# Rows sorted into slots by a product with a place matrix in the last FFN, and the third batch's experts moved behind the attention

**Profile.** One profiled execution on the slowest core, in us unless ns is written; L12 is line 12 of the kernel. 1 busy time (PEld: TensorE's weight loads), 2 busy tenths in 40 slices (PEclk: granted clock), 3 DMA queues, 4 the chain that ended last, 5 costly groups with the idle time before them and its releaser, 6 DMA issues.

```text
span 1588.9 us, 42465 instructions
## 1 busy us (share of the span) xinstructions
PE 1459.0 (92%) x18264; PEld 955.1 (60%) x18264; DVE 1041.9 (66%) x2187; ACT 894.9 (56%) x1697; POOL 270.7 (17%) x295
## 2 busy tenths in 40 slices
PE   6588989999999999999999999999999999999441
PEld 6587884556666656556666565666665556666341
DVE  6655845888655578886566788756668876556501
ACT  3334636665666656666666666666666666666120
POOL 3216452103000030120000402100003030000354
PEclk9699999999999999999999999999999999999665
DMA  7402112101000010010001111100011111000112
GB/s 233 165 26 62 43 51 61 25 17 47 15 15 16 15 52 22 23 41 15 15 15 32 41 29 38 39 15 15 14 36 38 28 31 32 15 15 2 36 55 56
DMA packets 46027, 61.18 MB, mean 39 GB/s; under 512 B 6916, under 2 KB 33953, under 8 KB 45713
## 3 DMA queue, kind: packets, MB, share of 16 engines
q1 hardware_dynamic: 36208, 39.57, 8.9%
q0 software_dynamic: 9632, 18.91, 4.3%
HBM read 23.83 MB, written 20.97 MB: 28 GB/s over the span
## 4 chain that ended last, share of the span: by engine, by line
PE 83%; DMA 5%; POOL 4%; issue 3%; DVE 3%; ACT 1%; SPq 0%; POOLq 0%; ACTq 0%; DVEq 0%
PE bank L841 28%; PE bank L849 28%; PE bank L767 6%; PE bank L782 4%; PE bank L772 4%; PE bank L979 3%; POOL xslots L500 3%; PE bank L975 3%; PE bank L312 2%; PE bank L323 2%; PE bank L936 1%; DMA slots_sb<-xslots 1%; DMA yslots<-xhat_r 1%; DMA w_sb<-in_w 1%; PE bank L619 1%
## 5 line engine op out<-in xcount | busy, mean ns | idle before, releaser
L878 ACT ACTIVATE prob<-bank,nmx 128x1024 f32<-128x1024 f32 x512 | 565.6, 1109 | 372.4 <-DVE nmx L869 372.4
L869 DVE TENSOR_REDUCE nmx<-bank 128x1 f32<-128x1024 f32 x512 | 603.2, 1220 | 224.0 <-PE bank L841 223.3
L849 PE MATMUL bank<-prob,vsc 64*64 64x512 f32 x4096 | 668.3, 591 | 0.1
L841 PE MATMUL bank<-q,k 64*64 64x512 f32 x2048 | 500.8, 592 | 3.9 <-ACT prob L878 3.1
L841 PE MATMUL bank<-q,ks 64*64 64x512 f32 x2048 | 450.0, 591 | 0.0
L849 PEld LDWEIGHTS bank<-prob,vsc 64*64 64x64 f32 x4096 | 236.2, 133 | 144.1 <-issue 106.1
L767 PE MATMUL bank<-xT,wqkv_sb 64*64 64x512 f32 x992 | 254.3, 589 | 0.0
L1336 POOL DMA_INDIRECT yg<-yslots,row_ring x80 | 80.1, 1001 | 808.3 <-PE bank L841 621.1
L841 PEld LDWEIGHTS bank<-q,ks 64*64 64x64 f32 x2048 | 129.0, 133 | 79.3 <-issue 41.3
L841 PEld LDWEIGHTS bank<-q,k 64*64 64x64 f32 x2048 | 133.6, 132 | 69.3 <-issue 45.5
L782 PEld LDWEIGHTS bank<-wl_sb,ctxT 64*64 64x64 f32 x1984 | 109.8, 133 | 47.7 <-PE bank L782 29.4
(11 more groups left out here) (215 smaller groups left out, 1563.7 us busy)
## 6 DMA issues: line engine op xcount, KB each, us to landing
ks<-k SPq DMA_DIRECT2D x64, 256.0 KB, 3.7
slots_sb<-xslots SPq DMA_DIRECT2D x8, 640.0 KB, 4.8
yslots<-slots_sb SPq DMA_DIRECT2D x8, 640.0 KB, 3.9
xslots<-xhat_r POOLq DMA_DIRECT2D x5, 512.0 KB, 8.0
yslots<-xhat_r POOLq DMA_DIRECT2D x5, 512.0 KB, 13.2
w_sb<-in_w SPq DMA_DIRECT2D x1, 2048.0 KB, 9.1
wqkv_sb<-in_wqkv SPq DMA_DIRECT2D x1, 2048.0 KB, 18.7
xslots<-xhat_r,row_s POOLq DMA_INDIRECT x128, 2.2
```

What stands on the lines that cost most here:

```text
L841: ins = nc.tensor.matmul(bank[rows(c), SC[h][n], :], kk[r, cols(2 * j + c, HD)], qst[pi % 2][r, cols(n, HALF)], start=True, stop=True)
L849: ins = nc.tensor.matmul(bank[rows(h), CX[n], :], vsc[s][rows(r), rows(h)], prob[g % 3][h][rows(r), cols(n, HALF)], start=(j == 0 and firs ...
L869: nc.vector.tensor_reduce(nmx[:, 2 * s + h:2 * s + h + 1], bank[:, SC[h][0]:SC[h][0] + 2, :], mybir.AxisListType.XY, ALU.max, negate=True) ...
L878: nc.scalar.activation(prob[g % 3][h][:].rearrange("p (n c) -> p n c", c=HALF), bank[:, SC[h][0]:SC[h][0] + 2, :], ACT.Exp, bias=nmx[:, 2 ...
```

**Old kernel.**

| engine | busy, us | share of the span |
|---|---|---|
| PE | 1459.0 | 92% |
| PE weight loads | 955.1 | 60% |
| DVE | 1041.9 | 66% |
| ACT | 894.9 | 56% |
| POOL | 270.7 | 17% |

**Computes.**

```python
capacity = int(T / E * CAP_FACTOR)          # 1024 / 8 * 1.25 = 160 rows for each of 8 experts
probs = jax.nn.softmax(x @ Wr, axis=-1)
topk_probs, topk_experts = jax.lax.top_k(probs, K)      # K = 2
pos_all = jnp.cumsum(onehot, axis=1) - onehot
keep = pos < capacity
buf = buf.at[e_flat, b_idx, pos_c].add(x_rep * keep[..., None])
h = jax.nn.relu(jnp.einsum('ebnc,ech->ebnh', buf, W1) + b1)
y = jnp.einsum('ebnh,ehc->ebnc', h, W2) + b2
y_tok = y[e_flat, b_idx, pos_c] * keep[..., None] * p_flat[..., None]
out = y_tok.reshape(B, T, K, C).sum(axis=2)
```

**Modification.** The chunks of slots, experts and answers are left out of batch 3's steps (`chunks_of` returns early), so that the second FFN of batch 2 stops there at its routing, its scatter and the load of its slots. Its experts run behind the loop, in `experts_tensor(pe, B, last_norm_tensor, ...)`; between them stand the norm's transposes (behind expert 2's `up` and expert 1's `down`), the logits (one expert later) and the places (behind expert 5) of batch 3. Its store is followed by all 16 gathers.

Batch 3's rows are no longer scattered through DRAM. DVE builds for each of 8 tiles a matrix `oh` of 128 rows by 1280 slots with a one where the row goes, and PE multiplies: `xsT` = rows transposed times `oh`. The rows are split into two float32r parts (`xh_hi`, `xh_lo`, on POOL), and both parts are multiplied and added, so six products for each tile, in three banks. The last gather is ordered by halves of the batch, and each half is combined and stored by itself.

```diff
@@ chunks_of
+            if b == B - 1:
+                return out
             for i in range(3):
                 out[33 + i] = ("slots", i)
@@ c_tensor, behind the loop
             pe.wait_ge(g_free, len(CHUNK))
+            slots_tensor(pe, B, 0)
             for n in range(2):
                 out_tensor(pe, NPAIRS - 1, n, PJ[n])
@@ c_sync
-                if s == 63:
+                if s == 63 and b < B - 1:
@@ new
+        SPREAD = [(0, 0, 4), (1, 4, 8), (5, 8, ST)]
+        def split_last(p):
+            for h in range(2):
+                hold(p, ln_xhat, T * 2 * B + 4 * h + 4)
+                t = slice(4 * h, 4 * h + 4)
+                nc.gpsimd.tensor_copy(xh_hi[:, t, :], xhat_r[:, t, :]).then_inc(t_hi, 1)
+                p.wait_ge(t_hi, h + 1)
+                nc.gpsimd.tensor_tensor(xh_lo[:, t, :], xhat_r[:, t, :], xh_hi[:, t, :].bitcast(F32), ALU.subtract).then_inc(t_lo, 1)
+        def spread_vector(v, step, m, b):
+            v.wait_ge(f_pos, m + 1)
...
+            for t in range(T):
+                nc.vector.tensor_tensor(oh_t[t][:], slot_no[:].unsqueeze(1).to_broadcast([P, E, CAP]),
+                                        place[:, t, :].unsqueeze(2).to_broadcast([P, E, CAP]), ALU.is_equal).then_inc(t_oh, 1)
...
+        def spread_tensor(pe, m):
+            pe.wait_ge(t_lo, 2)
+            for t in range(T):
+                pe.wait_ge(t_oh, t + 1)
+                for bk, lo, hi in SPREAD:
+                    for part in (xh_hi, xh_lo):
+                        ins = nc.tensor.matmul(bank[:, bk, 0:(hi - lo) * P], part[:, t, :],
+                                               oh_t[t][:].rearrange("p e c -> p (e c)")[:, lo * P:hi * P],
+                                               start=(t == 0 and part is xh_hi), stop=(t == T - 1 and part is xh_lo))
+                    if t == T - 1:
+                        ins.then_inc(f_str, 1)
+        def gather_last(p):
+            hold(p, f_idx, B + 1)
+            hold(p, g_comb, 2 * T * B)
+            hold(p, f_st, 16 * (B + 2))
+            for h in range(2):
+                for t in range(4 * h, 4 * h + 4):
+                    for k in range(2):
...
@@ sync
             c_sync(sp)
-            hold(sp, g_st, 16 * B)
-            load_slots(sp, B, B - 1)
+            store_slots(sp, B, B - 2)
             hold(sp, g_comb, 2 * T * B)
             store_out(sp, B - 2)
-            store_slots(sp, B, B - 1)
-            hold(sp, f_comb, 2 * T * (B + 1))
-            store_out(sp, B - 1)
+            store_slots(sp, B + 1, B - 1)
+            for h in range(2):
+                hold(sp, f_comb, 2 * T * B + T * (h + 1))
...
@@ gpsimd
             c_gpsimd(p)
-            scatter(p, B)
-            c_gather(p, B, [1])
-            hold(p, g_comb, 2 * T * B)
-            gather(p, step, B, B - 1)
+            split_last(p)
+            c_gather(p, B, range(2))
+            gather_last(p)
@@ vector
             norms_vector(v, step, [(2 * B, B - 1, xhat_r)])
-            route_vector(v, step, B, B - 1)
+            choose_vector(v, step, B)
+            spread_vector(v, step, B, B - 1)
             for k in range(2):
                 f_combine_vector(v, step, B, k, range(T))
-            combine_vector(v, step, B, B - 1)
+            combine_last(v)
@@ tensor
             c_tensor(pe)
-            ln_tensor(pe, 2 * B, xhat_r, LN_ROUTE)
-            logits_tensor(pe, B, 2 * B)
-            positions(pe, B)
-            slots_tensor(pe, B, THIRD_A)
-            experts_tensor(pe, B, lambda e: None, (c_res, 2 * NPAIRS))
+            experts_tensor(pe, B, last_norm_tensor(pe), (c_res, 2 * NPAIRS))
+            spread_tensor(pe, B)
+            experts_tensor(pe, B + 1, lambda e: None)
```

More of the change, by code:

```diff
@@ L394, in behind_scalar @@
             if with_experts:
-                slots_scalar(a, m - 1, third)
+                slots_scalar(a, m - 1, TR)
                 experts_scalar(a, m - 1, beside)
@@ L399, in behind_scalar, with slots_scalar, experts_scalar @@
                     beside(e)
-        def slots_scalar(a, m, third):
-            for i, (bk, lo, hi) in enumerate(TR[:2] + [(third, *TR[2][1:])]):
+        def slots_scalar(a, m, places):
+            for i, (bk, lo, hi) in enumerate(places):
                 a.wait_ge(f_str, 3 * m + i + 1)
                 nc.scalar.activation(xsT[:, lo * P:hi * P], bank[:, bk, 0:(hi - lo) * P], ACT.Copy).then_inc(f_xs, 1)
-        def experts_scalar(a, m, beside):
+        def experts_scalar(a, m, beside, kept_st=None):
             def hidden(e):
@@ L431, in experts_scalar, with choose_vector @@
                                      ACT.Copy).then_inc(f_ys, 1)
-        def route_vector(v, step, m, b):
+        def choose_vector(v, step, m):
             v.wait_ge(f_lg, m + 1)
@@ L454, in route_vector @@
             nc.vector.tensor_tensor(chosen[:], oh[:, 0], oh[:, 1], ALU.add).then_inc(f_m, 1)
+        def route_vector(v, step, m, b):
+            choose_vector(v, step, m)
             v.wait_ge(f_pos, m + 1)
@@ new lines, in last_norm_tensor, with beside, last_norm_scalar @@
+        def last_norm_tensor(pe):
+            def beside(e):
+                if e == 2:
+                    ln_tensor(pe, 2 * B, xhat_r, LN_ROUTE)
+                if e == 3:
+                    logits_tensor(pe, B, 2 * B)
+                if e == 6:
+                    positions(pe, B)
+            return beside
+        def last_norm_scalar(a):
+            def beside(e):
+                if e == 2:
+                    ln_scalar(a, 2 * B, xT_r, LN_ROUTE)
+                if e == 3:
+                    probs_scalar(a, B)
+            return beside
@@ new lines, in combine_last @@
+        def combine_last(v):
+            for h in range(2):
+                v.wait_ge(f_ga[h], 16 * T * B)
+                for k in range(2):
+                    if k == 1:
+                        v.wait_ge(f_comb, 2 * T * B + T * h + 4)
+                    for t in range(4 * h, 4 * h + 4):
+                        c = k * T + t
+                        nc.vector.scalar_tensor_tensor(out=row_of(B - 1, t), in0=yg[:, k, t, :], scalar=wtok_ring[:, B - 1, c:c + 1],
+                                                       in1=row_of(B - 1, t), op0=ALU.mult, op1=ALU.add).then_inc(f_comb, 1)
@@ L1359, in bass_hybrid @@
+        stage_t.close()
         block = keep.enter_context(nc.Block())
@@ L1407, in _ @@
             step.done(nc.gpsimd.iota(rev[:], [[-1, E]], base=E, channel_multiplier=0, allow_small_or_imprecise_dtypes=True))
+            step.done(nc.gpsimd.iota(slot_no[:], [[1, CAP]], base=1, channel_multiplier=0, allow_small_or_imprecise_dtypes=True))
             step.done(nc.gpsimd.iota(rowbase[:], [[SLOTS, B], [CAP, E]], base=0, channel_multiplier=0,
```

50 lines of the change are left out of this document (41 added, 9 removed).

**Forecast.** PE bounds the loop to about 1470 us; behind it runs a single chain of 105.2 us. Span 1588.9 - 19.0 - (105.2 - 89.5) = 1554.2, forecast time 1555 us; likeliest 1551 to 1559, range 1550 to 1566.

**After the run.** The edit saved 1.8% of the run time.

Over the runs beside each other the changed kernel takes 1561.09 us (median of 8, 1560.36 to 1561.73), the kernel before 1589.8 us: a ratio of 0.9819, interval 0.9808 to 0.9829, 28.7 us or 1.8% less. A second set of five runs gave 1560.34 us and 0.9808 (0.9795 to 0.9821). The forecast was 1555 us with a likeliest range of 1551 to 1559. So the direction and the outer range (1550 to 1566) held; the forecast itself missed by 6 us, and the time lies 2 us above the likeliest range. Both parts of the gain came, each smaller than forecast: the loop's 17.4 us for 19.0, the stretch behind it 12.5 for 15.7, and 0.8 more came from an earlier start of the loop.

A forecast was written before the change was run, and what follows sets the result against it.

The forecast's parts named there:

- The 23 steps: Loop steps of batch 3 that lose their chunks: from 117.1 us to about 103.1, 14.0 saved.
- the expert phase of 21.3: Full-clock PE phase behind the loop, from a batch's `up(0)` to its store, taken as 21.3 us without insertions.
- the net 0.6: Loop's end: 1.2 us saved by two lost answer chunks, against 0.6 for ten transposes ahead of the last output.
- X: End of stage C's last residual addition, 1483.7 us before; forecast 19.0 us earlier, at 1464.7.
- The loop's part: Loop without 30 chunks: sum 19.6 us saved, +0.6 for transposes, so its end comes 19.0 us earlier.
- 0.5 us for whatever slows the half of `xhat_r`: Norm behind the loop: 0.5 us, bounds 0 and 2, for the half overlapping the split on POOL.
- The clock: Rival: PE falls to half clock behind the loop, costing 5 to 12 us, time 1560 to 1567; chance 0.19.
- Batch 2's output in front of the store: SP's list behind the loop: output issued 0.9 us before the last store, transfers overlap, +1.0 us (bounds 0 and 2.5).
- the tail: Stretch from X to the end, 105.2 us before; forecast 89.5 with 1.0 for transfers and 0.5 for the norm.
- the compares bound: Rival: at 2.9 us a compare the product ends at +44.0 instead of +33.3, time 1566; chance 0.06.
- the loop doesn't shorten: Rival: scores, maximum and exponential set the loop's steps, so the 19.6 us fall away, time 1575; chance 0.04.
- Slower than before: Rival: compares between places and product lose the gain from 5.9 us each; at 6.5 the time is 1595; chance 0.02.

The follow-up runs named there:

- experiment 4: Changed kernel with three edits: later split on POOL, last store ahead of batch 2's output, norm's transposes and logits one expert later; 1555.28 us, run again 1554.85 us.
- experiment 1: Changed kernel, but the split on POOL waits for all eight tiles of `xhat_r` instead of four; 1557.67 us.
- experiment 5: Changed kernel with batch 2's experts still moved, but batch 3 scattered and loaded through DRAM as before, without split, compares and product; 1572.46 us.
- experiment 2: Changed kernel, but SP issues the last store of slots ahead of batch 2's output; 1559.17 us.
- experiment 8: Changed kernel with only the high parts in the product and the last store ahead of batch 2's output in SP's list; 1558.67 us.
- experiment 7: Changed kernel with only the high parts in the product, 24 matmuls instead of 48; 1560.99 us.
- experiment 9: Changed kernel with each of the eight compares done twice, the second writing the same values; 1571.59 us.
- experiment 3: Changed kernel, but the norm's transposes and the logits stand one expert later on PE and ACT; 1557.6 us.
- the repeat: The changed kernel once more, unaltered, over five rounds beside the kernel with three edits; 1560.34 us.
- experiment 6: Changed kernel with the place matrix, but batch 2's experts stay in the loop's steps of batch 3; 1572.05 us.

**Why the prediction was right and where it was not.**

**What held, within half a microsecond.** The 23 steps at 103.1 us, the five at 19.3 for 18.8; the compare's pitch of 1.40 us (11.31 for eight), taken from the addition of the earlier trace rows; the product's 9.3 us (1492.37 to 1501.7) with PE never waiting for a tile; the expert phase of 21.3 (21.4 in experiment 4, where nothing stands in front of the store); the last gathers, 19.6 us from first to last.

**The end of the loop.** The last three steps did not save the net 0.6 (from the last score maximum to X 14.4 us, before 14.0). Up to the second of the last four residual additions 0.3 is saved, where 1.2 was taken for the two answer chunks; from there to the third, with the ten transposes between, it takes 3.13 us instead of 2.42, where 0.6 was taken. The loop's part, forecast at 19.0 with the transposes ahead of the output, measures 17.4 between the same two points; X came 18.25 earlier, since this execution entered the loop 0.8 earlier.

**The norm beside the split: mis-sized.** The prediction took 0.5 us for whatever slows the half of `xhat_r` beside the split, with the bound at 2. It measured 1.5: 3.67 us for 2.14 (experiment 1). The step that failed is the choice of 0.5 in a range with no row inside. The Trainium skill (SBUF — State Buffer, Who interferes with whom) has VectorE and GpSimd share a port pair as an exclusive lock, from which the prediction had worked out up to 2 us. The trace agrees, with 1.5 us: the two slow instructions of DVE end 0.08 us behind the cast and the subtraction of POOL, and with POOL silent (experiments 1 and 5) none is slow.

**The clock: a rival that came in part.** It was priced at 5 to 12 us, with 3.4 in batch 2's experts and more in the product. What came is one period of 3.4 us, behind the norm's transposes, at 1.5 us; the product ran at full clock. The reason given against it, "neither pause is as long as 3.4 us", was no reason: here PE paused 0.36 and 1.02 us with a transpose between. Nor do these waits decide it. The same waits stand in six profiles with the early split and the norm at the third expert; in four the half clock follows (the changed kernel twice, experiments 2 and 8), in two (7 and 9) it doesn't. What makes the difference between them is open. In the five profiles with a shorter wait or none (1, 3, 4 twice, 5) it never came.

**Batch 2's output in front of the store: the sign was seen, the gate wasn't.** The combine was to end 0.9 us ahead of the store; it ended at +58.8 instead of +54.3: the gather could start 3.1 later, as all of batch 2 had, and its second indirect DMA came 2.88 us behind the first instead of 1.30. That is no effect of the change: before, the first two of the same gather stood at 1483.02 and 1485.90, in a row that the prediction does not use; its 19.6 us came from a gather that follows others closely. So the output is no longer "0.9 ahead", but goes out when the store is ready. The store was issued 1.1 us later behind `up(0)` than taken, 1.0 of it waiting in SP's list (its slots were ready at 1523.73), and landed 1.4 later than alone, where 1.0 was put for both: +1.5 beyond the 1.0.

**Smaller the other way.** From the first of the last gathers to the end are 27.5 us, forecast 28.4: behind the combine, which ends at 1555.37, half an output takes 2.8 us to the end where 3.6 was taken.

The account of the tail: 89.5 + 1.0 (norm) + 1.5 (clock) + 1.5 (queue and landing) - 0.9 = 92.6, measured 92.75. With X 0.75 later than forecast the span is 1558.2 instead of 1554.2. The last 2 us of the miss are no mechanism: the time outside the span was 2.5 us in this execution and 1.8 before (1.7 in the repeat), the profiled execution of before was 0.85 above its median, and this one's 0.4 below.

**Which cases fell.** That the compares bound: no, by the measured 1.40, but their cover is thin, 1.2 us, and behind it each microsecond costs its own length (experiment 9). That the loop doesn't shorten: no, experiment 5 has the 17 us without any matrix. Slower than before: no; even doubled compares left 19.4 us of gain.

**What to carry to other kernels.**

When work is moved to an engine that was idle beside a neighbour's critical instruction, ask what the two share, not only whether the new work has time: here four instructions of POOL, 3.8 us long and needed 16 us later, delayed the norm, and one waiting condition made them free. A transfer that is off the path but stands ahead of one on it in a queue belongs behind it; its own end had over 25 us of room. And look at the first instruction of a burst as well as at its pitch before a burst is called hidden.

**What the runs showed of the hardware that was not expected.**

- DVE and POOL: eight scalings of 128x128 take 2.14 to 2.19 us alone and 3.67 beside a cast and a subtraction of 128x512 on POOL; a cast to float32r of that size takes 0.61 to 0.68 us there, a subtraction 1.26 to 1.27.
- Gathers beside compares: an indirect DMA on POOL takes 1.09 to 1.23 us beside compares of two inputs on DVE (experiments 6 and 9), 1.00 otherwise. One takes longer: 2.09 us where the compares of experiment 6 begin, and 2.29 for the first in the changed kernel, beside the last compare.
- The first of a burst: behind the loop, where POOL has issued none for over 100 us, the second indirect DMA comes 2.55 to 2.9 us behind the first, also with DVE idle beside it (experiment 5: 1487.35, 1490.02), and 1.30 behind in the last gathers, 8 to 25 us after the ones before. The pause alone doesn't decide it: in the loop of the kernel before two bursts follow pauses of 178.7 us, and their second comes 2.14 us (567.86, 570.00) and 1.35 us (876.70, 878.05) behind the first. The cause is open.
- The clock: a period of 3.4 us at 1.2 GHz behind waits of 0.36 and 1.02 us of PE, in four of six profiles with the same waits.
